# A graph network kernel: own steps moved, the input stage cut in seven, column numbers in PSUM

## What was changed

The own steps of SyncE and ScalarE were the 61st of each 64 and the 29th of each 64; they become the 57th and the 61st. The input x is loaded in seven pieces of seven tiles, each with its statistics, and the projection of a tile starts when its piece is ready; ScalarE instead of VectorE copies the projections out of PSUM; the edge lists are worked on behind the tiles, all but the source numbers that the gathers need. In the layers the one-hots compare with column numbers that lie in PSUM (`iota_ps`) instead of SBUF.

```diff
-OWN_ACT, OWN_SP = 2 * BODY - GROUP, APART - GROUP
+
+OWN_SP, OWN_ACT = APART - 2 * GROUP, APART - GROUP
...
+
+    iota_ps = psum[:, BANKS, 0:W]
...
-            HX = NB // 2 * U
-            sp.dma_start(X[:, 0:HX, :], x[0:HX * P, :].rearrange("(n p) f -> p n f", p=P)).then_inc(x_in[0], 16)
+            def load_x(g):
+                end = min((g + 1) * U, NT - 1)
+                sp.dma_start(X[:, g * U:end, :], x[g * U * P:end * P, :].rearrange("(n p) f -> p n f", p=P)).then_inc(x_in[g], 16)
+
+            load_x(0)
             sp.dma_start(wA[:, :, 0:D], w_att.rearrange("(c p) f -> p c f", p=P)).then_inc(w_in, 16)
             sp.dma_start(a_bc, a_att.rearrange("h o -> (h o)").partition_broadcast(P)).then_inc(a_in, 16)
+            for g in range(1, NB):
+                load_x(g)
             sp.wait_ge(cleared, 1)
-            for v, chk in ((dst, cur), (src, schk)):
+            sp.dma_start(X[0:LAST, NT - 1, :], x[(NT - 1) * P:N, :]).then_inc(x_in[NB - 1], 16)
+            for v, chk in ((src, schk), (dst, cur)):
...
-            sp.dma_start(X[:, HX:NT - 1, :], x[HX * P:(NT - 1) * P, :].rearrange("(n p) f -> p n f", p=P)).then_inc(x_in[1], 16)
-            sp.dma_start(X[0:LAST, NT - 1, :], x[(NT - 1) * P:N, :]).then_inc(x_in[1], 16)
...
-            sp.wait_ge(masks_ready, 1)
-            sp.dma_start(mask_table.rearrange("(c p) x -> p c x", p=P), step_masks.rearrange("p c v e -> p c (v e)")).then_inc(masks_sent, 16)
-            sp.dma_start(any_table.rearrange("(c p) v -> p c v", p=P), step_any).then_inc(masks_sent, 16)
...
-            act.wait_ge(var_ready, 1)
-            act.activation(rstd[:], rstd[:], ACT.Sqrt).then_inc(std_ready, 1)
-            act.wait_ge(norm_ready, 1)
-
-            def normalised_tiles(i, count):
-                def normalise(u):
-                    n = i * PAIR + u
-                    act.wait_ge(h_tr, n + 1)
-                    act.nop(nofuse=True)
-                    act.activation(tileS[:, u % 2, :], X[:, bass.ds(n, 1), :], ACT.Relu, bias=shift[:, bass.ds(n, 1)],
-                                   scale=rstd[:, bass.ds(n, 1)]).then_inc(h_ready, 1)
-
-                for u in range(count):
-                    normalise(u)
-
-            all_tiles(act, normalised_tiles, False)
+            def deviation(g):
+                act.wait_ge(var_ready, g + 1)
+                act.activation(rstd[:, g * U:(g + 1) * U], rstd[:, g * U:(g + 1) * U], ACT.Sqrt).then_inc(std_ready, 1)
+
+            deviation(0)
+
+            def normalise(n):
+                g = n // U
+                if n % U == 0:
+                    act.wait_ge(norm_ready, g + 1)
+                if n % U == 1 and g + 1 < NB:
+                    deviation(g + 1)
+                act.wait_ge(h_tr, n + 1)
+                act.activation(tileS[:, n % 2, :], X[:, n, :], ACT.Relu, bias=shift[:, n:n + 1], scale=rstd[:, n:n + 1]).then_inc(h_ready, 1)
+
+            def save(n):
+                u = n % PAIR
+                if u % U == 0 and n >= PAIR:
+                    act.wait_ge(att_sent[u // U], n // PAIR * SENT)
+                act.wait_ge(proj_ready, n + 3)
+                act.activation(y_slot(u), dps[:, n % 2, 0:PX], ACT.Copy).then_inc(proj_copied, 1)
+
+            for n in range(NT + 2):
+                if n < NT:
+                    normalise(n)
+                if n >= 2:
+                    save(n - 2)
...
+
+            def scores_columns():
+                dve.wait_ge(w_in, 16)
+                dve.wait_ge(a_in, 16)
+                a4 = a_bc.rearrange("p (h s o) -> p h s o", h=HEADS, s=2)
+                pr = prod.rearrange("p (h o) -> p h o", h=HEADS)
+                for c in range(2):
+                    for half, col in ((1, D), (0, HD)):
+                        link(nc.vector.tensor_tensor(pr, wA[:, c, 0:D].rearrange("p (h o) -> p h o", h=HEADS), a4[:, :, half, :], ALU.mult))
+                        link(nc.vector.tensor_reduce(wA[:, c, col:col + HEADS], pr, AX.X, ALU.add))
+                dve.engine_nop().then_inc(wext_ready, 1)
+
+            def input_statistics(g):
+                dve.wait_ge(x_in[g], 32 if g == NB - 1 else 16)
+                for n in range(g * U, (g + 1) * U):
+                    nc.vector.bn_stats(input_stats[:, n, :], X[:, n, :])
+                layernorm(input_stats, g * U, (g + 1) * U)
+
...
+            input_statistics(0)
+            scores_columns()
+            layernorm_end(1, 0, U)
+            input_statistics(1)
+            for n in range(NT):
+                g = n // U
+                dve.wait_ge(h_tr, n + 3)
+                dve.wait_ge(proj_ready, n + 1)
+                nc.vector.tensor_copy(tileT[:, n % 2, :, :], tps[:, n % 2, 0:D].rearrange("p (c m) -> p c m", c=2)).then_inc(hT_ready, 1)
+                if n % U == 2 and g + 1 < NB:
+                    layernorm_end(g + 2, (g + 1) * U, (g + 2) * U)
+                if n % U == 3 and g + 2 < NB:
+                    input_statistics(g + 2)
+                if n == (NB - 2) * U + 3:
+                    dve.wait_ge(src_in, 48)
+                    nc.vector.tensor_copy(srowf, schk).then_inc(src_f, 1)
+                if n == (NB - 1) * U + 3:
+                    dve.wait_ge(srcT, 1)
+                    for b in range(2):
+                        w = min(STEPS - b * 512, 512)
+                        last = nc.vector.tensor_copy(gidx[:, b * 512:b * 512 + w], agg[:, 2 + b, 0:w])
+                    last.then_inc(gidx_ready, 1)
 
             dve.wait_ge(edge_in, 16 * 11)
...
-            def make_onehot(slot, col):
-
-                nc.vector.tensor_scalar(onehot[:, slot, :], iota_free[:], loc[:, col], None, ALU.is_equal).then_inc(onehot_ready, 1)
+            def make_onehot(slot, col, columns=iota_ps):
+
+                nc.vector.tensor_scalar(onehot[:, slot, :], columns, loc[:, col], None, ALU.is_equal).then_inc(onehot_ready, 1)
...
+            nc.vector.tensor_copy(iota_ps, iota_free[:])
...
+            turn(0)
+            for n in range(NT):
+                if n + 1 < NT:
+                    turn(n + 1)
+                if n == (NB - 1) * U:
+                    pe.wait_ge(src_f, 1)
+                    for c in range(SC):
+                        last = nc.tensor.transpose(agg[:, 2 + c // 4, c % 4 * P:(c % 4 + 1) * P], srowf[:, c, :], ident[:])
+                    last.then_inc(srcT, 1)
+                pe.wait_ge(hT_ready, n + 3)
+                pe.wait_ge(proj_copied, n + 1)
+                for c in range(2):
+                    last = nc.tensor.matmul(dps[:, n % 2, 0:PX], tileT[:, n % 2, c, :], wA[:, c, :], start=(c == 0), stop=(c == 1))
+                last.then_inc(proj_ready, 1)
+
             pe.wait_ge(steps_f, 1)
+            pe.wait_ge(proj_copied, NT + 2)
             for b in range(2):
...
-                if u != OWN_SP % BODY:
+                if u not in (OWN_SP % BODY, OWN_ACT % BODY):
                     empty = k - 1 if u == EMPTY % BODY else 0
                     return ((k - 1) * FETCHES + g) * 64 + (16 * (j + 1) - 16 * empty)
-                return ((k - 1) * FETCHES + g) * 32 + 16 * (1 + (j > 1))
+                return ((k - 1) * FETCHES + g) * 48 + 16 * (j + 1)
```

More of the change, by code:

```diff
@@ L179, in program @@
     assert at[0] <= 3 * NODES
+    input_stats = masks.rearrange("p b v e -> p (b v e)")[:, 0:NT * 6].rearrange("p (n k) -> p n k", k=6)
     stats = ybuf[:].rearrange("p u f -> p (u f)")[:, 0:NT * 6].rearrange("p (n k) -> p n k", k=6)
@@ L191, in program @@
     cleared, consts, selectors = S("cleared"), S("consts"), S("selectors")
-    edge_in, src_in, x_in, w_in, a_in = S("edge_in"), S("src_in"), [S("x_in0"), S("x_in1")], S("w_in"), S("a_in")
+    edge_in, src_in, x_in, w_in, a_in = S("edge_in"), S("src_in"), [S(f"x_in{g}") for g in range(NB)], S("w_in"), S("a_in")
+    x_again = [S("x_again0"), S("x_again1")]
+    src_f, srcT, gidx_ready = S("src_f"), S("srcT"), S("gidx_ready")
     dve_step, pool_step = S("dve_step"), S("pool_step")
@@ L344, in _ @@
             all_tiles(sp, send_att, False)
+            sp.wait_ge(masks_ready, 1)
+            sp.dma_start(mask_table.rearrange("(c p) x -> p c x", p=P), step_masks.rearrange("p c v e -> p c (v e)")).then_inc(masks_sent, 16)
+            sp.dma_start(any_table.rearrange("(c p) v -> p c v", p=P), step_any).then_inc(masks_sent, 16)
             def load_masks(c):
@@ L370, in _ @@
             sp.wait_ge(step_summed, BATCHES[2 * PAIRED + 1][1] + CREDIT)
-            sp.dma_start(X[:, 0:XT, :], x[0:XT * P, :].rearrange("(n p) f -> p n f", p=P)).then_inc(x_in[0], 16)
+            sp.dma_start(X[:, 0:XT, :], x[0:XT * P, :].rearrange("(n p) f -> p n f", p=P)).then_inc(x_again[0], 16)
             sp.wait_ge(step_summed, BATCHES[2 * PAIRED + 2][1] + CREDIT)
-            sp.dma_start(X[:, XT:NT - 1, :], x[XT * P:(NT - 1) * P, :].rearrange("(n p) f -> p n f", p=P)).then_inc(x_in[1], 16)
-            sp.dma_start(X[0:LAST, NT - 1, :], x[(NT - 1) * P:N, :]).then_inc(x_in[1], 16)
```

(75 more changed lines are left out.)

## The program it belongs to

```python
h = jnp.maximum(_layernorm(x, axis=-1), 0.0)
# attention: h = einsum(x, W); e = leaky_relu(s1[rows] + s2[cols])
# alpha = softmax of e over the edges of a row; out = relu(segment_sum(alpha * h[cols], rows))
x = x + _L0_gnn_ref(h, L0_gnn_W, L0_gnn_a, edge_index_t)
h = jnp.maximum(_layernorm(x, axis=-1), 0.0)
for k in range(5):
    agg = jax.ops.segment_sum(x[row] * norm, col, num_segments=n)
    x = x @ W0[k].T + agg @ W1[k].T
```

## The kernel as it stood

| what | us |
|---|---|
| profiled execution, its own time | 6630.58 |
| its span | 6628.5 |
| busy: PE / DVE / POOL / ACT | 5144.1 / 5124.0 / 4683.7 / 833.3 |
| edge lists: first operation of VectorE on them, start | 35.56 |
| from 73 to 170 us: gathers that GpSimd issued | 24 (22.73 us busy) |
| from 170 to 1265 us: gathers | 809 (779.33 us busy) |
| last gather of layer 1, start; first of layer 2, start | 2456.51; 2469.91 |
| ScalarE's first own fetch of layer 2, first issue; its last piece | 2470.55; 2533.63 (1.48 long) |
| five layers, from 1418 us | 1049, 1043, 1040, 1040, 1038 |

### Profiler output for the unedited kernel

How to read it: one execution, slowest core, us unless ns; L and a number is a source line. 1 busy time by engine, 2 the same in 40 slices (tenths; PEclk the granted TensorE clock), 3 DMA queues, 4 the chain that set the end, 5 groups by cost and what they waited for, 6 DMA issues and landing times.

```text
span 6628.5 us, 156329 instructions
## 1 busy us (share of the span) xinstructions
PE 5144.1 (78%) x24157; PEld 4086.8 (62%) x24157; DVE 5124.0 (77%) x11928; ACT 833.3 (13%) x3020; POOL 4683.7 (71%) x4941
## 2 busy tenths in 40 slices
PE   4577777658888887888886888886888887777777
PEld 3577766546666665666665666665666665566665
DVE  5677777858888877777786888876888887777777
ACT  1455566410000010000010000000000001000001
POOL 1777777337777776777776777776777777677777
PEclk9789899779999999999998999998999999999999
DMA  3444444233333343333353333344333344333334
GB/s 119 115 120 116 111 117 112 64 114 104 110 109 108 108 138 98 110 109 108 108 144 94 110 109 109 108 132 143 110 109 109 108 114 133 99 110 109 109 108 139
DMA packets 354249, 746.63 MB, mean 113 GB/s; under 512 B 101915, under 2 KB 197970, under 8 KB 353522
## 3 DMA queue, kind: packets, MB, share of 16 engines
q0 software_dynamic: 233136, 640.34, 34.2%
q1 hardware_dynamic: 68372, 58.67, 2.8%
q10 hardware_dynamic: 52014, 40.69, 1.9%
HBM read 686.35 MB, written 52.95 MB: 112 GB/s over the span
## 4 chain that ended last, share of the span: by engine, by line
PE 19%; issue 15%; POOL 9%; DVE 9%; DMA 4%; DVEq 3%; ACTq 3%; ACT 0%
PE psum L1144 19%; POOL RING L441 9%; DMA RING<-y_table,gidx 4%; DVE onehot L764 3%; DVE RING L896 3%; DVE BOTH L896 3%; ACTq L279 2%; DVEq L896 1%; DVEq L240 1%; ACTq L275 1%; DVEq L889 1%; DVEq L764 0%; PE psum L1155 0%; DVE tileT L914 0%; DMA y_table<-ybuf 0%
## 5 line engine op out<-in xcount | busy, mean ns | idle before, releaser
L441 POOL DMA_INDIRECT RING<-y_table,gidx x4025 | 3830.1, 952 | 1438.9 <-issue 1057.2
L1144 PE MATMUL psum<-RING,onehot 128*128 128x256 f32 x16120 | 3851.1, 388 | 882.2 <-DVE onehot L764 327.6
L1144 PEld LDWEIGHTS psum<-RING,onehot 128*128 128x128 f32 x16120 | 2954.3, 191 | 1749.2 <-DVE onehot L764 1050.6
L896 DVE TENSOR_TENSOR BOTH<-BOTH,psum 128x512 f32 x2496 | 1708.1, 684 | 494.3 <-PE psum L1144 486.5
L764 DVE TENSOR_SCALAR onehot<-iota_free,loc 128x256 f32<-128x256 f32 x4162 | 1558.7, 375 | 304.6 <-PE psum L1144 202.5
L896 DVE TENSOR_TENSOR RING<-RING,psum 128x512 f32 x1664 | 1137.6, 684 | 320.5 <-PE psum L1144 319.2
L422 POOL DMA_INDIRECT RING<-att_table,gidx x832 | 802.1, 964 | 387.0 <-issue 237.6
L1052 PE MATMUL psum<-onehot,RING 128*87 128x128 f32 x4992 | 726.2, 305 | 196.4 <-DVE onehot L767 113.5
L1052 PEld LDWEIGHTS psum<-onehot,RING 128*87 128x87 f32 x4992 | 650.7, 177 | 255.7 <-DVE onehot L767 135.7
L481 ACT ACTIVATE RING<-RING 128x64 f32<-128x64 f32 x2496 | 598.5, 335 | 0.3
L799 DVE TENSOR_TENSOR BOTH<-BOTH,psum 87x384 f32 x832 | 456.7, 549 | 126.5 <-PE psum L1052 122.0
(11 more groups left out here) (175 smaller groups left out, 1416.3 us busy)
## 6 DMA issues: line engine op xcount, KB each, us to landing
horner<-y_table ACTq DMA_DIRECT2D x8320, 1.0 KB
wA<-y_table SPq DMA_DIRECT2D x8320, 1.0 KB
RING<-y_table,gidx POOLq DMA_INDIRECT x4025
y_table<-ybuf ACTq DMA_DIRECT2D x196, 128.0 KB
RING<-att_table,gidx POOLq DMA_INDIRECT x832, 2.8
y_table<-ybuf SPq DMA_DIRECT2D x49, 128.0 KB
res_table<-RING SPq DMA_DIRECT2D x1, 6272.0 KB, 25.2
BOTH<-res_table SPq DMA_DIRECT2D x1, 6272.0 KB, 29.4
```

Of the source, the lines that this page charges most:

```text
L441: pool.indirect_dma_start(rows[:, t % BODY, :], None, table, bass.IndirectOffsetOnAxis(ap=gidx[:, t:t + 1], axis=0)).then_inc(rows_landed[ ...
L896: return nc.vector.tensor_tensor(t, t, agg[:, b, :].rearrange("p (w f) -> p w f", w=2), ALU.add)
L1144: last = nc.tensor.matmul(agg[:, s, w * D:(w + 1) * D], onehot[:, s, w * P:(w + 1) * P], fetch[who][:, b, :] if who else rows[:, h * GROUP ...
```

## Forecast, written ahead of the run

GpSimd's issue of gathers was taken to set the pace in the layers. From 6632.8 us, 90 less for stalls and 40 less for the input stage gave 6503; 7 added for layer ends made 6510 us, range 6465 to 6575.

## On the chip

New time over old: 0.9837, so faster.

The changed kernel takes 6526.25 us (median of four runs, 6516.13 to 6527.56) against 6633.75 us for the kernel before (four runs): a ratio of 0.9837, 95% interval 0.982 to 0.9854, or 107.5 us less. The forecast was 6510 us with a range of 6465 to 6575.

A forecast was written before the change was run, and what follows sets the result against it.

The forecast's parts named there:

- GpSimd's rate, not TensorE's wait, prices the stall: In the layers: a layer gives back the 18 us GpSimd stands, not the 27 us TensorE waits.
- Five times 18 us: Over the five layers: moving the own steps removes an 18 us GpSimd stall in each, 90 us.
- the rows of SyncE: SyncE's own step, moved to the 57th: rows wanted about 70 us after a layer's start are there in time.
- Input stage, 40 us: Before the first gather: loading in pieces ends the tiles near 95 us, edge work hides behind 32 gathers; 40 us gained.
- One-hots from PSUM, counted as nothing: VectorE in the layers: some 50 ns more a step hidden, shorter stretched gathers might bring 0 to 20 us; none counted.
- neither sets the pace: VectorE waits for TensorE in the layers and neither is the limit, so some 50 ns more a step is hidden.
- ScalarE behind its time at a layer's end: Layer turns: ScalarE at over 4 us a tile would add over 100 us in each of four, near 6900; slower 0.04.
- The 7 us added: Layer ends: allowance because ScalarE begins finishing tiles about 40 us later and may not be done in time.

## Looking back

### Why the prediction was right, and where it was off

**The main cause.** The change gains because GpSimd, which issues the gathers (one each 1.25 us), sets the pace of the layers, and it no longer stands still for 18 us in them. Before, ScalarE's own step was the 29th of each layer, its 128 rows took about 65 us to come, TensorE waited, the 16 slots filled, and GpSimd stood for 31.12 us in layer 1 and for 17.69 to 18.92 us in each other layer. With the own steps put back alone the kernel took 6598.62 instead of 6526.25 us, and those stalls were back: 72.4 us of the 107.5. With the one-hots reading SBUF on both sides the same step is worth 73.7 us (6592.59 against 6518.86 us). The input stage is the other part: with it alone the kernel took 6592.59 us, 41.4 less than before. The third part, one-hots from PSUM, gave nothing: with them back on SBUF alone the kernel took 6518.86 us. The parts add up: 73.7 and 41.4 less 7.4 is 107.7. In the profiles of the pair that reads SBUF, moving the own steps makes layers 1 to 5 shorter by 21.9, 15.1, 15.9, 5.0 and 17.6 us, 75.5 in all.

**GpSimd's rate, not TensorE's wait, prices the stall: right.** TensorE had waited 27 us a layer, and the forecast counted 18, the time for which GpSimd stood. Layers 2, 3 and 5 became 19 to 20 us shorter. Seen with the one-hots reading SBUF, these layers are 15.1, 15.9 and 17.6 us shorter with the own steps moved (first gather to first gather, or to the end, of two kernels that differ in that alone), for stalls of 17.55, 18.11 and 18.51 us.

**Five times 18 us: this is the term that was mis-sized.** The forecast took 90 us for the stalls of five layers and the runs showed 72 to 74. It said that the rows of SyncE, wanted about 70 us after a layer's start, would be there. In layers 2, 3 and 5 they were. In layer 4 SyncE first issues the 6272 KB copy of the residual, and the small load of the source numbers stands behind it: its first row was issued 30.3 us after the layer's start, its last 92.6 us after it, and TensorE waited for the rows; GpSimd stood 13.71 us. In layer 1 the same happens behind the store of the residual: first row 23.6 us after the start, and 7.20 us of idle time. Two errors partly cancel, and that is luck: the forecast took 18 us for layer 1 too, where GpSimd had stood 31.12 us, so the five old stalls were 104.70 us and not 90, and 20.91 us of stalls stay. Of the 83.8 us between them 72 to 74 came back; 5.9 us went to longer turns (below), and the rest is open.

That SyncE was late before the change as well could be read from the old trace, in SyncE's timeline of layer 4:

```profile
4546.73 0.43 SPq L390 DMA_DIRECT2D BOTH<-res_table  x1
...
4577.70 62.37 SPq L279 DMA_DIRECT2D wA<-y_table  x128
```

The first row came 30.2 us after the layer's start at 4547.46; the stall for ScalarE's step hid it. With the index loads ahead of the copies the kernel took 6512.31 us, and the two stalls shrank to 3.38 and 2.61 us. The Trainium skill ("DMA: Bandwidth & Descriptors", section "Queues, rings and completion order") says that each DMA engine consumes the descriptors of a ring in the order of the ring. The trace of the changed kernel is in keeping with it: the copy landed 29.4 us after its issue at 4460.45 us, and the first row, which needs the small load, was issued 1.6 us after that landing. Part of the delay lies in the issue itself, though: SyncE's instruction for the small load took 19.71 us behind the copy's, and 0.25 us where it went ahead of it.

**Input stage, 40 us: right.** It gave 41.4 us by the run with it alone, and the steps were near the forecast ones: statistics of the first piece begin at 6.01 us, the first tile can be normalised at 14 us (forecast: 12), the source numbers are out of PSUM at 89.4 us, and the first gather starts at 98.55 us (forecast: 95 for the tiles' end). How much each of the stage's three changes gave is open. The rest of the edge work, from 91.70 us, and the clearing of the sums, 16.06 us from 116.92, end at 132.98 us; the copy of the first scores at 141.76 us still waits for the gathers (8.79 us of idle time, ended by a gather's landing). So that work is hidden, with under 9 us to spare before the first operation that needs it.

**One-hots from PSUM, counted as nothing: right in the sum, wrong in the parts.** The forecast gave 50 ns more a one-hot, hidden, and perhaps less stretching of gathers. The one-hot went from 375 to 475 ns, twice the cost forecast, and in VectorE's sequence a step from 0.91 to 0.99 us. The stretching did end: 39 to 72 of 805 gathers in a layer were over 0.99 us long before, 0 to 4 after, and with PSUM the gathers of layer 3 take 1005.65 us from first to last start, without it 1011.35. But in layer 1 it is not hidden: GpSimd had eleven short waits and a turn of 22.27 us before layer 2, and with the one-hots put back to SBUF alone it had no such waits and a turn of 14.61 us. Why it is layer 1 alone stays open: VectorE has one more operation in each 16 steps there (484 ns), but it has one more in layer 4 too (about 410 ns), without such waits. By the profiles layer 1 is 17.3 us longer with PSUM than without it (1050.58 against 1033.29 us), and layers 2 to 5 are 2.5 to 5.4 us shorter each, which is near 0 in sum. The sentence that VectorE "neither sets the pace" failed for layer 1.

**ScalarE behind its time at a layer's end: a wait that was feared and did not come, narrowly.** The forecast was that its finishing of 49 tiles would start about 40 us nearer to a layer's end, and it added 7 us for that. In layer 2 the finishing starts 98.8 us before the next layer's first gather, where it was 135.5 us. ScalarE needs 1.9 to 2.0 us for most tiles and 1.6 us for those just before the last, where a much slower kernel would have needed over 4. With the own steps in the old places it stood idle 16.63 us before the last tile of layer 2 (ScalarE's timeline, input stage alone changed):

```profile
3465.96 0.51 ACT L554 ACTIVATE ybuf<-RING,dinv 128x256 f32<-128x256 f32 x1 [16.63 <-DVE RING L914]
```

and with them moved, one-hots from SBUF, it comes up tile after tile and stands 2.80 us, where 1.1 us is what it stands before each of the tiles ahead of it:

```profile
3426.83 0.51 ACT L554 ACTIVATE ybuf<-RING,dinv 128x256 f32<-128x256 f32 x1 [1.09 <-DVE RING L914]
...
3428.43 0.51 ACT L554 ACTIVATE ybuf<-RING,dinv 128x256 f32<-128x256 f32 x1 [1.10 <-DVE RING L914]
...
3431.74 0.51 ACT L554 ACTIVATE ybuf<-RING,dinv 128x256 f32<-128x256 f32 x1 [2.80 <-DVE RING L914]
```

So some 1.7 us of slack are left there. The four turns between layers did grow when the own steps were moved, each by 1.2 to 2.1 us and 5.9 us in all (from 10.00 to 12.50 us to 11.26 to 14.61 us, one-hots from SBUF). The 7 us added are thus near in size, but not through ScalarE, which still waited for the last sum. Of a layer's last eight steps two now are own steps where one was, which fits, but no run isolates it.

### What to carry to other kernels

Price a stall at the engine that sets the pace: TensorE waited 27 us a layer, GpSimd stood about 18 of them, and 15 to 18 came back in the three layers where nothing else was late. Before a wait is moved away, look in each repetition of the loop for the wait that stands right behind it: here SyncE's rows were just as late in layers 1 and 4, behind a large copy in the same queue, and two small loads issued ahead of that copy were worth about 14 us. Put nothing urgent directly behind a large copy: whichever small transfer stood there had its issue held for 12 to 20 us. And when one engine's operation is made longer because it has slack, check each pass by itself, not the average one. The loads ahead of the copy and the one-hots from SBUF were not run together.

### What the runs showed of the hardware that was not expected

GpSimd's gathers and VectorE's one-hots get in each other's way when the one-hots read their 128x256 operand from SBUF: single one-hots took up to 586 ns where the mean is 375, and 31 to 72 of the 805 gathers of a layer were over 0.99 us long. With that operand in PSUM 0 to 9 gathers were, in three kernels, and the mean gather went from 952 or 953 to 946 or 948 ns. The Trainium skill ("SBUF — State Buffer", section "SBUF: two separate sides") says that VectorE and GpSimd share one pair of SBUF ports, which an instruction of VectorE takes in a mode that uses two ports, or with two SBUF inputs against a GpSimd instruction that reads SBUF, and that the other engine then blocks. The traces agree with contention that goes when one operand leaves SBUF, but what they show is a stretch of about 0.1 us in one gather of 11 to 26, not gathers that wait for a whole one-hot; they show neither a port nor which of the two conditions holds here.

The 128 row transfers of one own step are issued in 62.3 us, 0.49 us each, also beside the other queue's. The DMA instruction that SyncE issues directly behind one of 6272 KB is held: 19.71 us for a load of 512 bytes that took 0.25 us elsewhere, 18.01 us for a row of 1 KB, both behind the load of the residual in layer 4. Behind the store of the same size in layer 1 it was 16.59 and 12.23 us.
